# A graph-attention layer on one core: the ring of masks from two slots per sign to four

## The chip, the cores and the metric

The kernel runs on one core of one Trainium2 chip. The metric is the device time of one execution in microseconds (us), and a kernel's figure is the median of its runs. Five engines matter: TensorE (PE in the rows, its weight loads PEld), VectorE (DVE), ScalarE (ACT), GpSimd (POOL) and SyncE (SP), which issues all DMAs. Each engine works through its own list of instructions in order; where one needs the work of another, it waits on a semaphore.

## The reference

One layer of graph attention followed by a feed-forward part, over 8192 nodes of 512 features, in float32:

```python
h = _layernorm(x, ln1_g, ln1_b)
Wh = h @ W                                   # 8192 x 64
e = f_src[:, None] + f_dst[None, :]          # f_src, f_dst: Wh times the halves of a
e = jnp.where(e >= 0, e, ALPHA * e)
att = jax.nn.softmax(jnp.where(adj > 0, e, MASK_VAL), axis=1)
h_prime = att @ Wh
x = x + (h_prime @ fc_w.T + fc_b)
h2 = _layernorm(x, ln2_g, ln2_b)
m = jax.nn.gelu(h2 @ fc1_w.T + fc1_b, approximate=False) @ fc2_w.T + fc2_b
return x + m
```

`adj` is an 8192 x 8192 matrix of 0 and 1 in int32, of which about 256 MB are read. The kernel uses that exp(leaky(s+d)) is a product of a factor of the row and a factor of the column once the sign of s+d is known. So the softmax needs no exponentials of 8192 x 8192 elements, but two masks: where there is an edge and s+d is positive, and where there is an edge and it is negative.

## The kernel before

**Stages.** For about the first 128 us the kernel normalises x, projects it and prepares the factors. Then come 16 attention blocks of 512 target nodes (numbered 0 to 15 below). Each block walks over all 8192 source nodes in 32 groups `q` of two tiles of 128. The feed-forward part of earlier nodes is woven into the same 32 steps, in two halves of 16 steps `c`; its hidden tiles are numbered `h` = 0 to 7. Blocks 0 and 1 are written out; blocks 2 to 15 run in a hardware loop of two blocks per turn; two more steps without attention end the work. Block 0 also prepares the weights of the feed-forward part (on DVE, POOL and PE), and has no feed-forward work of its own.

**The chain of one group.** DVE `sign` (L702, two instructions) writes +0.5 or -0.5 into a slot of `sign_ring`, and `mask_sign` (L714) multiplies that by the adjacency tile, which SP has loaded into `adj_ring` (four slots). ACT (L522, L523) makes from it the two masks `mpos` and `mneg`. PE `attention` multiplies the masks with the weights `wpos` and `wneg` (L895, L896) and with the denominators' columns (L903), and gives the mask slot back.

**What sets the order.** Each engine's list is written out by hand; tables like `FC1_AT`, `GELU_AT`, `SPLIT_AT`, `FC2_AT` say at which step `c` a piece of the feed-forward part stands. In a step, PE does `fc2` (L965), then `fc1` (L949), then the rest, then `attention`. ACT does the masks, then the two Gelu instructions of a hidden tile (L530, L532). DVE does `mask_sign(q)`, `sign(q+1)`, then its share of the epilogue (L726 to L750) and of the second layernorm (`rows_and_stats`, L761 to L769; `normalise`, L774; `low_half`, L780), and `finish_rows` (L787) in step 15 of each half. POOL does the residual's bias (L435), the power -1/2 (L440) and the low part of the hidden tile (L445, `m_lo`), which `fc2` waits for.

**The waits around the rings.** ACT waits for `masks_free`, which PE raises at the end of `attention`:

```python
act.wait_ge(signed, ib * NQ + (q + (RA + 1)))
act.wait_ge(masks_free, ib * NQ + (q + 1))
src = sign_ring[:, q % RM, :]
act.activation(mpos[:, q % RM, :], src, ACT.Relu, scale=2.0).then_inc(masks, 1)
```

PE starts `masks_free` at `RM`, so ACT may be `RM` groups ahead of PE: the masks of group q wait for the attention of group q - 2. DVE's `sign` waits for `masks`, which starts at `2 * RM`, so the sign of group q waits for the masks of group q - 2; one constant, `RM = 2`, sets both rings. SP issues the load of an adjacency tile when the tile four groups earlier was used (`signed`).

Of the kernel before, what the change touches and what calls it, by code (L numbers as in the profile page):

```python
# [7 lines left out]
ALU = mybir.AluOpType  # L8
# [4 lines left out]
BF16 = mybir.dt.bfloat16  # L13
# [13 lines left out]
BLK = 512  # L27
# [2 lines left out]
PAIR = 2  # L30
NQ = NT // PAIR
RA = 4
RM = 2
RX = 4
SUB = 256
NS = BLK // SUB
# [39 lines left out]
def gat_layer(nc, x, adj_tiles, w, w_t, a, fc_wt, fc_b, ln1_g, ln1_b, ln2_g, ln2_b,  # L76
# [9 lines left out]
    with ctx:  # L86
        def sb(name, shape, dt):
            return ctx.enter_context(nc.sbuf_tensor(name, shape, dt))
# [4 lines left out]
        def sem(name):  # L93
            return ctx.enter_context(nc.semaphore(name))
# [14 lines left out]
        fc2_lo = sb("fc2_lo", [P, HT, D], F32R)  # L109
        mpos = sb("mpos", [P, RM, PAIR * BLK], F32R)  # L110
        mneg = sb("mneg", [P, RM, PAIR * BLK], F32R)
        h2_hi = sb("h2_hi", [P, KT, SUB], F32R)
# [22 lines left out]
        def part(start, kib):  # L135
            return arena[:, start * KIB:(start + kib) * KIB]
# [10 lines left out]
        sact = part(24, 2)[0:NT, 0:3 * P].rearrange("p (c n) -> p c n", c=3)  # L147

        adj_ring = part(0, 16).bitcast(I32).rearrange("p (r n) -> p r n", r=RA)
        sign_ring = part(16, 4).bitcast(BF16).rearrange("p (r n) -> p r n", r=RM)  # L150
        s_bc = part(20, 4).rearrange("p (r n) -> p r n", r=2)
        a_bc = part(24, 2)
        c_bc = part(26, 2)
# [36 lines left out]
        ps_wh = banks[4:6]  # L190
        ps_wa, ps_misc = banks[6:8]
        ps_dt, ps_dmax, _, ps_s = ps_t
        ps_pos, ps_neg, ps_den, ps_x = banks[0:4]
        ps_f = banks[4:6]
# [52 lines left out]
        masks = sem("masks")  # L247
# [204 lines left out]
        @block.scalar  # L452
        def _(act):

            act.sem_inc(masks, 2 * RM)
            act.sem_inc(wh_sb, 4)
            act.sem_inc(gelu_made, 2)
            act.wait_ge(consts_in, 16 * CONSTS)
# [40 lines left out]
            def high_weights(p):  # L499

                tiles = slice(p * WT, (p + 1) * WT)
                for c, wdst in enumerate((wpos, wneg)):
                    if p == 0:
                        act.wait_ge(full0_made, c + 1)
                    else:
                        act.wait_ge(full_made, 2 * (p - 1) + c + 1)
                    act.copy(wdst[:, tiles, 0:F], full[c][:, tiles, :]).then_inc(hi_copied, 1)

            def block_act(ib, par, attn, steps):

                act.activation(warm[:, 1:2], warm[:, 0:1], ACT.Gelu)
                for q in range(NQ):
                    half, c = divmod(q, HALF)
                    back, front = steps[half]
                    n = 2 * ib - 3 + half
                    if isinstance(ib, int) and ib == 0 and q in WEIGHTS_AT:
                        high_weights(WEIGHTS_AT.index(q))
                    if attn:
                        act.wait_ge(signed, ib * NQ + (q + (RA + 1)))
                        act.wait_ge(masks_free, ib * NQ + (q + 1))  # L520
                        src = sign_ring[:, q % RM, :]
                        act.activation(mpos[:, q % RM, :], src, ACT.Relu, scale=2.0).then_inc(masks, 1)  # L522
                        act.activation(mneg[:, q % RM, :], src, ACT.Relu, scale=-2.0).then_inc(masks, 1)  # L523
                    for h in range(HT):
                        if back and c == GELU_AT[h]:
                            act.wait_ge(f_ps, n * HT + (h + 2))
                            act.wait_ge(m_made, n * HT + (h + 1))
                            act.wait_ge(m_free, n * HT + (h + 1))

                            act.activation(gl[:, h % 2, :], ps_f[h % 2][:, 0:SUB], ACT.Gelu,  # L530
                                           bias=fc1_bias[:, h:h + 1])
                            act.activation(m_hi[:, h % 2, :], ps_f[h % 2][:, 0:SUB], ACT.Gelu,  # L532
                                           bias=fc1_bias[:, h:h + 1]).then_inc(gelu_made, 1)
                    for t in range(TS):
                        if front and c == HI_AT[t]:
                            act.wait_ge(xt2, n * TS + (TS + t + 2))
                            if t == 0:
                                act.wait_ge(f_ps, n * HT + (HT + 1))
                            act.copy(h2_hi[:, :, t * P:(t + 1) * P],
                                     ps_x[:, :].rearrange("p (k n) -> p k n", k=KT)).then_inc(h2hi_made, 1)  # L540

            blocks(act, block_act)


        @block.vector
        def _(dve):
# [73 lines left out]
            for i in range(3):  # L620
                for c, ddst in enumerate((den_pos, den_neg)):
                    src = bd[:, c, :] if i == 0 else cols[:, c, :]
# [3 lines left out]
                if i < 2:  # L626
                    for c, ddst in enumerate((den_pos, den_neg)):
                        src = bd[:, c, :] if i == 0 else cols[:, c, :]
# [68 lines left out]
            def sign(ib, par, q):  # L697

                dve.wait_ge(masks, ib * (2 * NQ) + (2 * q + 2))
                for u in range(PAIR):  # L700
                    j = PAIR * q + u
                    ins = dve.tensor_scalar(sign_ring[:, q % RM, u * BLK:(u + 1) * BLK], s_bc[:, par, :],  # L702
                                            negd[:, j:j + 1], 0.5, ALU.is_ge, ALU.subtract)
                ins.then_inc(sign_made, 1)
                if q == NQ - 1:
                    dve.wait_ge(sign_made, ib * NQ + NQ)
                    dve.sem_inc(s_free, 1)

            def mask_sign(ib, q):

                k = ib * NQ + q
                dve.wait_ge(sign_made, k + 1)
                dve.wait_ge(adj_in[q % RA], ib * (16 * NQ // RA) + 16 * (q // RA + 1))
                dve.scalar_tensor_tensor(out=sign_ring[:, q % RM, :], in0=adj_ring[:, q % RA, :], scalar=0.0,  # L714
                                         in1=sign_ring[:, q % RM, :], op0=ALU.is_gt, op1=ALU.mult
                                         ).then_inc(signed, 1)

            def epilogue(ib, q):
# [70 lines left out]
            def block_dve(ib, par, attn, steps):  # L789
                if attn:  # L790

                    dve.wait_ge(s_in[par], s_loads(ib, par))
                    sign(ib, par, 0)
                for q in range(NQ):
                    half, c = divmod(q, HALF)
                    back, front = steps[half]
                    n = 2 * ib - 3 + half
                    if attn:
                        mask_sign(ib, q)
                        if q + 1 < NQ:  # L800
                            sign(ib, par, q + 1)
                    if isinstance(ib, int) and ib == 0:
                        if q in WEIGHTS_AT:
                            low_weights(WEIGHTS_AT.index(q))
                        prepare(q)
                    if steps[0][1]:
                        epilogue(ib - 1, q)
                    for t in range(TS):
                        if front and c == LO_AT[t]:
                            low_half(n + 1, t)  # L810
                        if front and c == X2_AT[t]:
                            rows_and_stats(n + 1, half, t)
                        if front and c == XN_AT[t]:
                            normalise(n + 1, half, t)
                    if back and c == Y_AT:
                        finish_rows(n, half)
# [217 lines left out]
```

## Time and profile before

| what | value |
|---|---|
| time, median of 3 runs | 1907.4 us (1902.84 to 1910.76) |
| profiled execution, first to last instruction (span) | 1900.1 us |
| PE busy | 1770.1 us (93%) |
| DVE busy | 1608.9 us (85%) |
| ACT busy | 1305.2 us (69%) |
| POOL busy | 460.2 us (24%) |
| DMA queue q1 (all of the program's transfers) | 336.82 MB, 52.8% of 16 engines' span |
| one adjacency tile, issue to landing | 512 KB, 3.4 us (median of 512) |
| mean granted TensorE clock | 0.961 |

For the profiled execution the profile gives the span alone, 7.3 us less than the median. The busy time is the union of an engine's instructions; PE's is modelled at the ends and counts as busy while matmuls overlap. A wait is put down to whatever released it: `ACT mpos L522 <- PE bank L903` reads as "ACT stood idle before its mask at L522 until PE's L903 was done". A `q` behind an engine means its sequencer (a semaphore alone), and "issue" means that nothing that the profile shows was waited for.

### The profile page before, as it was taken

What the parts mean: (1) busy time and instruction counts of PE and PEld (TensorE: products, weight loads), DVE (VectorE), ACT (ScalarE), POOL (GpSimd) and SP (SyncE); (2) the same over time, 40 slices, a digit from 0 to 9 for tenths busy, and PEclk for the clock granted to TensorE, in tenths of its full rate; (3) what the DMA queues carried; (4) which work ended last, traced back from release to release, by engine and by line L of the source; (5) the groups of instructions that cost most, each with busy time, mean ns of one, the idle gap of its engine ahead of it and who ended that gap; (6) DMA issues with size and microseconds to landing.
All of it is one profiled execution on the core that took longest, in us unless ns stands there. A gap on an engine that the chain in (4) does not pass through costs nothing.

```text
span 1900.1 us, 32717 instructions
## 1 busy us (share of the span) xinstructions
PE 1770.1 (93%) x10286; PEld 1253.2 (66%) x10286; DVE 1608.9 (85%) x2404; ACT 1305.2 (69%) x1733; POOL 460.2 (24%) x414
## 2 busy tenths in 40 slices
PE   6978779999989998999999998999989998999998
PEld 6865336666666666766666666666666666666677
DVE  7869898989888998889888998889888988889831
ACT  4546567777767777777767776777767776777732
POOL 1120112222212222222222222222212122222222
PEclk9976689999999999999999999999999999999999
DMA  5515656565655555565556555565646555465510
GB/s 210 201 36 205 216 192 200 184 206 178 206 173 188 181 192 185 172 204 188 206 171 206 173 185 176 181 206 178 210 163 216 174 194 170 169 205 186 185 46 22
DMA packets 96151, 339.02 MB, mean 178 GB/s; under 512 B 11747, under 2 KB 12067, under 8 KB 93926
## 3 DMA queue, kind: packets, MB, share of 16 engines
q1 hardware_dynamic: 95974, 336.82, 52.8%
q8 instruction: 92, 1.51, 0.3%
q14 instruction: 85, 0.70, 0.1%
HBM read 319.90 MB, written 16.88 MB: 177 GB/s over the span
## 4 chain that ended last, share of the span: by engine, by line
issue 62%; POOL 15%; PE 14%; DVE 5%; ACT 2%; DMA 1%; POOLq 0%; SPq 0%; ACTq 0%; DVEq 0%; PEldq 0%
POOL m_lo L445 9%; POOL arena L435 5%; PE bank L848 3%; PE bank L949 3%; PE bank L965 3%; DVE arena L714 1%; PE bank L895 1%; DVE arena L702 1%; PE bank L834 1%; PE bank L896 1%; PE bank L903 1%; DMA arena<-in_adj_tiles 1%; DMA arena<-in_fc_wt 1%; ACT mneg L523 0%; ACT mpos L522 0%
## 5 line engine op out<-in xcount | busy, mean ns | idle before, releaser
L522 ACT ACTIVATE mpos<-arena 128x1024 fp32r<-128x1024 bf16 x512 | 542.3, 1059 | 297.1 <-PE bank L903 152.9
L714 DVE SCALAR_TENSOR_TENSOR arena<-arena 128x1024 bf16<-128x1024 int32 x512 | 674.1, 1317 | 29.6 <-DVE arena L750 4.5
L702 DVE TENSOR_SCALAR arena<-arena,negd 128x512 bf16<-128x512 f32 x1024 | 532.5, 562 | 105.5 <-ACT mneg L523 90.8
L523 ACT ACTIVATE mneg<-arena 128x1024 fp32r<-128x1024 bf16 x512 | 535.6, 1046 | 0.0
L895 PE MATMUL bank<-mpos,wpos 128*128 128x512 f32 x1024 | 458.6, 448 | 53.4 <-ACT mneg L523 28.7
L445 POOL TENSOR_TENSOR m_lo<-arena,m_hi 128x256 fp32r<-128x256 f32 x256 | 215.0, 844 | 927.0 <-ACT m_hi L532 927.0
L896 PE MATMUL bank<-mneg,wneg 128*128 128x512 f32 x1024 | 415.4, 406 | 0.0
L895 PEld LDWEIGHTS bank<-mpos,wpos 128*128 128x128 f32 x1024 | 199.5, 195 | 144.1 <-ACT mneg L523 39.9
L530 ACT ACTIVATE arena<-bank,fc_bias 128x256 f32<-128x256 f32 x256 | 118.7, 464 | 189.1 <-PE bank L949 165.2
L965 PE MATMUL bank<-fc_hi,m_hi 128*128 128x512 f32 x512 | 229.2, 448 | 11.6 <-POOL m_lo L445 10.1
L896 PEld LDWEIGHTS bank<-mneg,wneg 128*128 128x128 f32 x1024 | 200.7, 196 | 43.7 <-issue 14.4
L949 PE MATMUL bank<-h_hi,fc_hi 128*128 128x256 f32 x1024 | 180.5, 300 | 31.5 <-issue 26.9
L903 PE MATMUL bank<-mneg,den_neg 128*3 128x512 bf16 x1024 | 204.5, 396 | 0.0
L903 PE MATMUL bank<-mpos,den_pos 128*3 128x512 bf16 x1024 | 204.4, 396 | 0.0
L965 PE MATMUL bank<-fc_lo,m_hi 128*128 128x512 f32 x512 | 202.0, 394 | 0.0
L965 PE MATMUL bank<-fc_hi,m_lo 128*128 128x512 f32 x512 | 201.5, 394 | 0.0
L949 PEld LDWEIGHTS bank<-h_hi,fc_hi 128*128 128x128 f32 x1024 | 147.8, 195 | 66.6 <-issue 61.1
L903 PEld LDWEIGHTS bank<-mpos,den_pos 128*3 128x3 bf16 x1024 | 42.9, 81 | 192.6 <-issue 192.6
L440 POOL TENSOR_TENSOR rstd<-var_eps,minus_half 128x1 f32<-128x1 f32 x64 | 99.0, 1547 | 288.7 <-DVE var_eps L769 288.7
L949 PE MATMUL bank<-h_hi,fc_lo 128*128 128x256 f32 x1024 | 168.2, 288 | 0.0
L949 PE MATMUL bank<-h_lo,fc_hi 128*128 128x256 f32 x1024 | 167.5, 287 | 0.0
L965 PEld LDWEIGHTS bank<-fc_hi,m_hi 128*128 128x128 f32 x512 | 95.7, 187 | 90.4 <-issue 55.1
(112 smaller groups left out, 1854.9 us busy)
## 6 DMA issues: line engine op xcount, KB each, us to landing
arena<-in_adj_tiles SPq DMA_DIRECT2D x512, 512.0 KB, 3.4
xin<-in_x SPq DMA_DIRECT2D x16, 1024.0 KB, 4.9
arena<-in_x SPq DMA_DIRECT2D x32, 512.0 KB, 4.5
out<-arena SPq DMA_DIRECT2D x32, 512.0 KB, 4.9
arena<-sac_dram SPq DMA_DIRECT2D x49, 256.0 KB, 6.9
arena<-in_fc_wt SPq DMA_DIRECT2D x2, 2048.0 KB, 9.8
fcw<-in_fc_wt SPq DMA_DIRECT2D x2, 128.0 KB, 2.8
arena<-in_fc_b SPq DMA_DIRECT2D x1, 256.0 KB, 4.4
```

The costliest lines, as they stand in the source:

```text
L440: pool.tensor_tensor(rstd[:, t:t + 1], var_eps[:, t:t + 1], minus_half[:, t:t + 1], ALU.pow).then_inc(rstd2, 1)
L445: pool.tensor_tensor(m_lo[:, h % 2, :], gl[:, h % 2, :], m_hi[:, h % 2, :].bitcast(F32), ALU.subtract).then_inc(m_made, 1)
L522: act.activation(mpos[:, q % RM, :], src, ACT.Relu, scale=2.0).then_inc(masks, 1)
L523: act.activation(mneg[:, q % RM, :], src, ACT.Relu, scale=-2.0).then_inc(masks, 1)
L530: act.activation(gl[:, h % 2, :], ps_f[h % 2][:, 0:SUB], ACT.Gelu, bias=fc1_bias[:, h:h + 1])
L702: ins = dve.tensor_scalar(sign_ring[:, q % RM, u * BLK:(u + 1) * BLK], s_bc[:, par, :], negd[:, j:j + 1], 0.5, ALU.is_ge, ALU.subtract)
L714: dve.scalar_tensor_tensor(out=sign_ring[:, q % RM, :], in0=adj_ring[:, q % RA, :], scalar=0.0, in1=sign_ring[:, q % RM, :], op0=ALU.is_gt ...
L895: pe.matmul(ps_pos[:, :], wpos[:, j, :], mpos[:, r, cut], start=(j == 0), stop=(j == NT - 1))
L896: pe.matmul(ps_neg[:, :], wneg[:, j, :], mneg[:, r, cut], start=(j == 0), stop=(j == NT - 1))
L903: ins = pe.matmul(ps_den[o:o + 3, :], dw[:, j, :], half, start=(q == 0), stop=(q == NQ - 1), tile_position=(0, o))
L949: ins = pe.matmul(ps_f[h % 2][:, 0:SUB], wt[:, k, cut], v[:, k, :], start=(i == 0), stop=(i == 3 * KT - 1))
L965: ins = pe.matmul(ps_y[t][:, :], m[:, h % 2, cut], wt[:, h, :], start=False, stop=(h == HT - 1 and i == 2))
```

## The change

`RM`, the number of mask slots per sign, goes from 2 to 4. What the constant set for the ring of signs is now set by a new constant, `RS = 2`, so that ring and its waits stay as they were. `mpos` and `mneg` grow from 8 to 16 KiB per partition each (1024 float32 per slot), and the builder is told to set aside a dynamic DMA scratch of 1024. `pe.sem_inc(masks_free, RM)`, `r = q % RM` in `attention` and the wait at the end of a block follow the constant; their lines don't change. No instruction is added, removed or reordered.

```diff
-RM = 2
+RM = 4
+RS = 2
...
-        sign_ring = part(16, 4).bitcast(BF16).rearrange("p (r n) -> p r n", r=RM)
+        sign_ring = part(16, 4).bitcast(BF16).rearrange("p (r n) -> p r n", r=RS)
...
-            act.sem_inc(masks, 2 * RM)
+            act.sem_inc(masks, 2 * RS)
...
-                        src = sign_ring[:, q % RM, :]
+                        src = sign_ring[:, q % RS, :]
...
-                    ins = dve.tensor_scalar(sign_ring[:, q % RM, u * BLK:(u + 1) * BLK], s_bc[:, par, :],
+                    ins = dve.tensor_scalar(sign_ring[:, q % RS, u * BLK:(u + 1) * BLK], s_bc[:, par, :],
...
-                dve.scalar_tensor_tensor(out=sign_ring[:, q % RM, :], in0=adj_ring[:, q % RA, :], scalar=0.0,
-                                         in1=sign_ring[:, q % RM, :], op0=ALU.is_gt, op1=ALU.mult
+                dve.scalar_tensor_tensor(out=sign_ring[:, q % RS, :], in0=adj_ring[:, q % RA, :], scalar=0.0,
+                                         in1=sign_ring[:, q % RS, :], op0=ALU.is_gt, op1=ALU.mult
...
-    nc = bacc.Bacc("TRN2", target_bir_lowering=False, num_devices=1)
+    nc = bacc.Bacc("TRN2", target_bir_lowering=False, num_devices=1, dynamic_dma_scratch_size=1024)
```

## Rows read from the trace of the kernel before

**Rows 1.** Busy time by stretch, block 8 (us, per engine busy, PE clock, DMA):
```profile
975.80:1078.70 102.90, 100.71 (x585) 69.79 (x583) 90.60 (x131) 75.93 (x100) 26.63 (x24) 1.00 0.56 190
```
**Rows 2.** Waits of ACT and DVE, blocks 2 to 15 (us in total, times, longest):
```profile
ACT mpos L522 <- PE bank L903: 138.9, 183, 2.3
DVE arena L702 <- ACT mneg L523: 80.3, 141, 1.9
```
**Rows 3.** Waits of PE, blocks 0 and 1:
```profile
PE bank L895 <- ACT mneg L523: 28.7, 26, 4.1
```
**Rows 4.** Waits of PE, blocks 2 to 15:
```profile
PE bank L949 <- issue: 26.9, 6, 5.6
PE bank L965 <- POOL m_lo L445: 9.0, 14, 0.6
PE bank L895 <- PE bank L965: 8.0, 28, 0.3
PE bank L895 <- ACT mpos L522: 4.1, 14, 0.4
```
**Rows 5.** Timeline, block 7, group 5 (start us, us, instruction, idle before):
```profile
880.07 1.06 ACT L522 ACTIVATE mpos<-arena 128x1024 fp32r<-128x1024 bf16 x1 [1.40 <-PE bank L903]
881.03 1.04 ACT L523 ACTIVATE mneg<-arena 128x1024 fp32r<-128x1024 bf16 x1
883.27 0.79 PE L895 MATMUL bank<-mpos,wpos 128*128 128x512 f32 x1
```
**Rows 6.** Timeline, block 8, group 25, ACT and PE:
```profile
1052.87 1.05 ACT L523 ACTIVATE mneg<-arena 128x1024 fp32r<-128x1024 bf16 x1
1056.17 0.49 PE L895 MATMUL bank<-mpos,wpos 128*128 128x512 f32 x1 [0.28 <-ACT mpos L522]
```
**Rows 7.** Timeline, block 0, groups 19 to 31, DVE, ACT and PE:
```profile
201.25 0.88 DVE L702 TENSOR_SCALAR arena<-arena,negd 128x512 bf16<-128x512 f32 x2 [2.10 <-ACT mneg L523]
207.77 1.23 DVE L714 SCALAR_TENSOR_TENSOR arena<-arena 128x1024 bf16<-128x1024 int32 x1 [3.36 <-DMA arena<-in_adj_tiles]
228.54 1.06 ACT L522 ACTIVATE mpos<-arena 128x1024 fp32r<-128x1024 bf16 x1 [0.71 <-PE bank L903]
230.58 0.88 DVE L702 TENSOR_SCALAR arena<-arena,negd 128x512 bf16<-128x512 f32 x2 [0.57 <-ACT mneg L523]
233.11 0.88 DVE L702 TENSOR_SCALAR arena<-arena,negd 128x512 bf16<-128x512 f32 x2 [0.39 <-ACT mneg L523]
239.59 0.50 PE L895 MATMUL bank<-mpos,wpos 128*128 128x512 f32 x1 [0.73 <-ACT mneg L523]
241.26 0.69 DVE L726 TENSOR_TENSOR arena<-arena,bank 128x512 f32<-128x512 f32 x1 [0.81 <-PEq L908]
```
**Rows 8.** Timeline, block 1, groups 7 to 9, ACT and DVE:
```profile
263.03 1.06 ACT L522 ACTIVATE mpos<-arena 128x1024 fp32r<-128x1024 bf16 x1 [0.65 <-PE bank L903]
265.07 0.88 DVE L702 TENSOR_SCALAR arena<-arena,negd 128x512 bf16<-128x512 f32 x2 [0.51 <-ACT mneg L523]
```
**Rows 9.** Waits of DVE, block 7, 863 to 902 us: the longest total:
```profile
DVE mv L767 <- DVE stats L764: 0.3, 2, 0.2
```
**Rows 10.** Waits of DVE, block 8, 966 to 1002 us: the longest total:
```profile
DVE arena L702 <- ACT mneg L523: 2.9, 5, 1.4
```
**Rows 11.** Timeline, block 8, steps 7 to 11, ACT, DVE, POOL and PE:
```profile
999.17 0.48 ACT L530 ACTIVATE arena<-bank,fc_bias 128x256 f32<-128x256 f32 x1 [3.47 <-PE bank L949]
1001.93 1.37 DVE L702 TENSOR_SCALAR arena<-arena,negd 128x512 bf16<-128x512 f32 x2 [0.22 <-ACT mneg L523]
1002.09 0.93 POOL L445 TENSOR_TENSOR m_lo<-arena,m_hi 128x256 fp32r<-128x256 f32 x1
1009.74 1.61 POOL L440 TENSOR_TENSOR rstd<-var_eps,minus_half 128x1 f32<-128x1 f32 x1 [6.72 <-DVE var_eps L769]
1012.35 0.50 PE L965 MATMUL bank<-fc_hi,m_hi 128*128 128x512 f32 x1 [0.64 <-POOL m_lo L445]
```
**Rows 12.** Timeline, block 7, steps 6 to 10, POOL and DVE:
```profile
886.51 3.71 POOL L435 TENSOR_TENSOR arena<-arena 128x512 f32<-128x512 f32 x2
887.55 2.95 DVE L702 TENSOR_SCALAR arena<-arena,negd 128x512 bf16<-128x512 f32 x2
896.31 0.88 DVE L702 TENSOR_SCALAR arena<-arena,negd 128x512 bf16<-128x512 f32 x2
```

## The prediction, made before the changed kernel ran

> **What bounds the kernel now.** I read the page's busy times first (PE 93%, DVE 85%, ACT 69%), then the busy time by stretch. In the steady part PE is the bound: in block 8 it is busy for 100.71 of 102.90 us, DVE for 90.60 and ACT for 75.93 [rows 1]. So a wait is worth something only if it ends on PE. That is why I read the waits by engine and by stretch next, and not as one table: the change takes away ACT's wait for a mask slot, which looks large, 138.9 us in blocks 2 to 15, with 80.3 us of DVE's waiting for ACT behind it [rows 2]. But ACT waits there because PE, which is full, has not used the older masks yet.
>
> PE's own waits settle it. In blocks 2 to 15 the largest is "issue", 26.9 us in 6 pieces, one at each turn of the loop, where PE waits for nothing that another engine makes [rows 4]. Next come 9.0 us in 14 pieces for POOL's `m_lo` and 8.0 us for PE's own last matmul; only 4.1 us, 0.28 each, are put down to masks [rows 4], and those are misread: in group 25 of block 8 the masks were done at 1052.87 + 1.05 = 1053.92 and PE began at 1056.17, 2.25 us later [rows 6]. (The release named, mpos of L522, is that of the next group; behind `fc`, PE waits there for its own product.) PE does wait for masks in blocks 0 and 1, 28.7 us in 26 pieces [rows 3].
>
> **The change part by part.** It removes one dependency: the masks of group q wait for the attention of group q - 4, not q - 2. It adds no instruction, no DMA and no wait, and moves none past another in any queue, SP's and POOL's included. Only the moment can shift at which an instruction runs.
>
> *Steady blocks, the masks.* A typical place: ACT waits 1.40 us for PE before the masks of group 5, which are done at 881.03 + 1.04 = 882.07; PE takes them at 883.27 [rows 5]. They were 1.20 us early with two slots. With four they would be some 2.6 us early. Value on the path: 0. The cover is PE's own work in each step; without it the 1.40 us would count.
>
> *Block 0.* DVE sets the pace, with the preparation of the weights. Around group 19 it loses 2.10 us to ACT, which waits for PE, but at 207.77 it waits 3.36 us more for an adjacency tile that lands when it lands [rows 7]: a DVE that is earlier there waits longer. Gain up to that point: 0. Behind it ACT loses 0.71 us to PE, and DVE 0.57 and 0.39 us to ACT, 0.96 together; DVE waits for no other engine from there to the end of the block, and PE takes the last masks with an idle 0.73 us before them [rows 7]. PE's last group, and so DVE's epilogue, which waits for it at 241.26 [rows 7], come about 1.0 us earlier. Bounds: 0, and 28.7 us for all of PE's waits in both blocks [rows 3]; I take 1.0, since DVE's two rows carry it.
>
> *Block 1, first half.* ACT loses 0.65 us to PE and DVE 0.51 us to ACT [rows 8], DVE still sets the pace: 0.5 us. Bounds 0 and 0.65.
>
> *Steady blocks, the one wait of PE behind DVE.* `fc2` waits 0.64 us for `m_lo` [rows 11], 14 times, once per block [rows 4]. `m_lo` stands in POOL's list behind the power at 1009.74, which waited for DVE's variance (L769) [rows 11]. Can a DVE that is less held up bring this forward? In block 7, which follows no turn of the loop, it can't: from 863 to 902 us DVE has no wait for ACT at all, the longest total is 0.3 us for its own result [rows 9]. In block 8, which follows a turn, DVE loses 2.9 us to ACT [rows 10]. It would win these, but meets an anchor: the signs at 1001.93 need the masks of group 8, which stand in ACT's list behind the Gelu at 999.17, and that waited 3.47 us for PE's `fc1` [rows 11]. No mask slot changes this. What the earlier DVE does change is POOL: the `m_lo` at 1002.09 now runs against the pair of signs at 1001.93, which takes 1.37 us [rows 11] where a free one takes 0.88 [rows 12]. With the variance before it done up to 2.9 us sooner, that `m_lo` is over before the signs start, and the chain to the wait of `fc2` is 1.37 - 0.88 = 0.49 us shorter. In the six blocks behind a turn (the six pieces of "issue" [rows 4]) that is 6 x 0.49 = 2.9 us. Bounds: -2.9 if the clash only moves to the next instruction of that chain, and 6 x 0.64 = 3.8. I take 2.9, by the row of the free pair.
>
> *The scratch and the larger tiles.* All transfers run on one hardware queue that SP feeds, and no row shows a time that hangs on an address or on that size: 0. An adjacency load may also start earlier, with `signed`; it takes 3.4 us and is asked for four groups ahead, so this hides either way.
>
> Sum: 1.0 + 0.5 + 2.9 = 4.4 us. The profiled execution would go from 1900.1 to 1895.7 us of span; it lay 7.3 us under the median of the runs, and taken off that median the time is 1907.4 - 4.4 = **1903.0 us**, 0.2% less. What is late next is PE itself.
>
> **The rivals.**
>
> *PE's wait for POOL goes whole* in all 14 blocks: 9.0 + 1.5 = 10.5 us, 1896.9. For it: the wait is short, and everything before it on ACT may move forward by 1 to 2 us. Against it: block 7, where DVE has no wait to lose and PE's wait is the same size. Chance 9%.
>
> *The masks are what PE lacks in blocks 0 and 1*: all 28.7 us go, 1878.7. Against it: DVE's own work and the adjacency tile at 207.77 [rows 7]. Chance 3%. The Trainium skill (Perfetto Trace Analysis, Optimization Strategy) says that a gap repeating on the engine that should be saturated can mean too few buffers; here the repeating gaps that the ring makes stand on ACT, which has time to spare, and those on PE name another cause.
>
> *Slower: POOL and DVE collide more often.* With four slots ACT's Gelus come up to 1.40 us earlier [rows 5], and so POOL's `m_lo` and bias; these block DVE. One clash costs a pair of signs 0.49 us, and behind the bias add of 3.71 us a pair takes 2.95, which is 2.07 more than free [rows 12]. In the first half of a block DVE has no slack [rows 9], so a clash more lengthens PE's wait for `m_lo` one for one. One more per block: 14 x 0.49 = 6.9 us, less the 1.5 of blocks 0 and 1, 1912.8; two: 14 x 0.98 = 13.7, 1919.6. It decides against the kernel from 1.5 / 14 = 0.11 us per block, and passes 0.5% from (9.5 + 1.5) / 14 = 0.79. Against it: the clashes are there already, and moving one mostly trades it. Chance 10% for one, 7% for two. The Trainium skill (SBUF — State Buffer, Who interferes with whom) says that the two engines share a port pair under an exclusive lock, held for a whole instruction, and that issue order decides who blocks; the 2.95 us agree with it.
>
> *Nothing happens on PE's path*, the deeper ring fills and stands: 1907.4. Chance 20%.
>
> **How the numbers follow.** 51% for the forecast, whose own range is 1899 to 1908; 20, 9, 3, 10 and 7% for the rivals. What this kernel can tell from no change is about 0.5%, 9.5 us: faster is the first two rivals, 0.12; slower two clashes per block, 0.07; the rest, 0.81, is within. The range, 1895 to 1912.5, holds the forecast, the case of nothing and most of the first rival and of one clash, and leaves out the masks of block 0 and two clashes.
>
> **What would show it.** ACT's 138.9 us of waiting for PE should fall well below half, and DVE's 80.3 with it, while PE's busy time by block stays. PE's wait for masks in blocks 0 and 1 should stay near 27 us. The wait for `m_lo` should stay near 0.64 in blocks like 7 and shrink in those like 8; the pair of signs there should take 0.88. The prediction is wrong if a block like 7 or 8 changes by over 0.8 us, or if blocks 0 and 1 together change by over 5.

## The result: 1896.05 us, 0.6% faster

With four slots per sign the kernel takes 1896.05 us (median of 8 runs, 1891.76 to 1899.22); the kernel before, run beside it, takes 1908.98 (8 runs, 1902.72 to 1916.15). The ratio is 0.9937, with a 95% interval of 0.9916 to 0.9958. The forecast was 1903.0 with a range of 1895 to 1912.5. The time is inside the range and the sign is right, but the change is past the 0.5% for which I gave "faster" a chance of only 0.12. The profiled execution took 1897.32 us with a span of 1895.5; forecast was a span of 1895.7. That agreement is luck in part, as the table of parts below shows.

In the kernels with four slots the lines of the profile stand one higher than before: the signs are L703, the masks L523 and L524, `m_lo` L446, attention L896 and L897, `fc1` L950, `fc2` L966, `fc` L928. First the page's busy times after:

```profile
PE 1772.9 (94%) x10286; PEld 1256.2 (66%) x10286; DVE 1580.4 (83%) x2404; ACT 1300.1 (69%) x1733; POOL 478.3 (25%) x414
```

PE does the same work in the same busy time, to 3 us. DVE is 28.5 us less busy and POOL 18.1 us more. Neither got other instructions, so their instructions run against each other at other moments (an inference; the clashes shown below are a few of them).

ACT's other waits before, blocks 2 to 15 (waiter, what for, us in total, times, longest):

```profile
ACT arena L530 <- PE bank L949: 127.4, 49, 4.9
ACT mpos L522 <- DVE arena L714: 92.1, 51, 3.1
```

Waits of ACT and DVE after, blocks 2 to 15:

```profile
ACT mpos L523 <- DVE arena L715: 171.8, 115, 6.0
ACT arena L531 <- PE bank L950: 165.5, 50, 5.7
...
ACT mpos L523 <- PE bank L904: 2.0, 1, 2.0
...
DVE arena L703 <- ACT mneg L524: 67.9, 50, 2.5
```

The last ACT row answers to the 138.9 us of [rows 2]: the wait for a mask slot is as good as gone. It didn't become free time. Before, ACT waited 92.1 us for DVE's finished signs, now 171.8; for PE's `fc1` 127.4, now 165.5. With the 138.9 these made 358.4 us; now the three make 339.3. DVE's wait for ACT fell from 80.3 to 67.9 us only, in 50 pieces in place of 141: what is left are the long ones.

PE's waits after, blocks 0 and 1:

```profile
PE bank L896 <- ACT mneg L524: 26.7, 21, 5.7
```

and in blocks 2 to 15:

```profile
PE bank L950 <- issue: 25.2, 6, 4.5
PE bank L896 <- PE bank L966: 8.1, 28, 0.3
PE bank L966 <- POOL m_lo L446: 6.3, 14, 0.7
PE bank L896 <- PE bank L928: 4.0, 14, 0.3
```

Against [rows 4] two rows differ beyond "issue". The wait for `m_lo` fell from 9.0 to 6.3 us. And the 4.1 us that stood against the masks (`ACT mpos`) now stand, at 4.0 us in the same 14 pieces, against PE's own `fc`: the row of before was a misreading, as the prediction said, and no mask wait of PE is left in blocks 2 to 15 to be removed.

**Where the time went.** I cut each profile at PE's first mask product of blocks 0, 2 and 15. "Opening" is what lies before the first cut, where PE uses no masks; "even" and "odd" are the blocks 2 to 14 and 3 to 13, each odd one with the turn of the loop that follows it. For two slots these are the means of three profiles (the kernel before twice, and the larger tiles with two slots in use), for four slots of the changed kernel's three.

| part | two slots, us | four slots, us | change | forecast |
|---|---|---|---|---|
| opening | 134.7, 135.3, 143.5 | 135.3, 143.5, 137.7 | none to be told | 0 |
| blocks 0 and 1 | 207.6 | 206.2 | -1.4 | -1.5 |
| even blocks | 720.0 | 717.2 | -2.8 | -2.9 |
| odd blocks with turns | 651.5 | 649.5 | -2.0 | 0 |
| block 15 and tail | 186.2 | 186.0 | -0.2 | 0 |
| behind the opening | 1765.4 (1765.1 to 1765.6) | 1759.0 (1757.7 to 1760.2) | -6.4 | -4.4 |

So behind the opening the changed kernel is 6.4 us faster, 0.34% of the whole time. The two ranges there lie 5 us apart, and each is under 3 us wide.

### The profile page after: what moved, and what is told of

Same layout as the page of the kernel before. It is cut to its first block, busy times and chain, and to the rows that moved or that the text cites. A ratio compares the mean times of both kernels' runs of the same rounds, so it can differ in the third digit from the quotient of the medians.

```text
span 1895.5 us, 32717 instructions
## 1 busy us (share of the span) xinstructions
PE 1772.9 (94%) x10286; PEld 1256.2 (66%) x10286; DVE 1580.4 (83%) x2404; ACT 1300.1 (69%) x1733; POOL 478.3 (25%) x414
## 4 chain that ended last, share of the span: by engine, by line
issue 61%; POOL 16%; PE 13%; DVE 7%; DMA 1%; ACT 1%; POOLq 0%; SPq 0%; ACTq 0%; DVEq 0%; PEldq 0%
POOL m_lo L446 10%; POOL arena L436 5%; PE bank L849 3%; PE bank L950 3%; PE bank L966 3%; DVE arena L715 2%; DVE arena L703 2%; POOL rstd L441 2%; PE bank L835 1%; PE bank L896 1%; PE bank L897 1%; DMA arena<-in_adj_tiles 1%; DMA arena<-in_fc_wt 1%; PE bank L904 1%; PE bank L928 0%
## 5 line engine op out<-in xcount | busy, mean ns | idle before, releaser
L523 ACT ACTIVATE mpos<-arena 128x1024 fp32r<-128x1024 bf16 x512 | 542.6, 1060 | 233.8 <-DVE arena L715 227.0
L703 DVE TENSOR_SCALAR arena<-arena,negd 128x512 bf16<-128x512 f32 x1024 | 518.7, 548 | 89.7 <-ACT mneg L524 73.0
L524 ACT ACTIVATE mneg<-arena 128x1024 fp32r<-128x1024 bf16 x512 | 536.9, 1049 | 0.0
L896 PE MATMUL bank<-mpos,wpos 128*128 128x512 f32 x1024 | 460.1, 449 | 51.2 <-ACT mneg L524 26.7
L446 POOL TENSOR_TENSOR m_lo<-arena,m_hi 128x256 fp32r<-128x256 f32 x256 | 232.7, 914 | 872.2 <-ACT m_hi L533 872.2
L897 PE MATMUL bank<-mneg,wneg 128*128 128x512 f32 x1024 | 416.8, 407 | 0.0
L896 PEld LDWEIGHTS bank<-mpos,wpos 128*128 128x128 f32 x1024 | 200.8, 196 | 141.8 <-ACT mneg L524 57.7
L966 PE MATMUL bank<-fc_hi,m_hi 128*128 128x512 f32 x512 | 229.4, 448 | 7.6 <-POOL m_lo L446 7.4
L897 PEld LDWEIGHTS bank<-mneg,wneg 128*128 128x128 f32 x1024 | 201.5, 197 | 43.8 <-issue 14.4
L950 PE MATMUL bank<-h_hi,fc_hi 128*128 128x256 f32 x1024 | 180.5, 300 | 30.1 <-issue 25.2
L966 PE MATMUL bank<-fc_lo,m_hi 128*128 128x512 f32 x512 | 202.2, 395 | 0.0
L966 PE MATMUL bank<-fc_hi,m_lo 128*128 128x512 f32 x512 | 201.4, 393 | 0.0
L950 PEld LDWEIGHTS bank<-h_hi,fc_hi 128*128 128x128 f32 x1024 | 147.9, 195 | 65.1 <-issue 59.6
L950 PE MATMUL bank<-h_lo,fc_hi 128*128 128x256 f32 x1024 | 168.6, 288 | 0.0
L950 PE MATMUL bank<-h_hi,fc_lo 128*128 128x256 f32 x1024 | 168.5, 288 | 0.0
L966 PEld LDWEIGHTS bank<-fc_hi,m_hi 128*128 128x128 f32 x512 | 95.7, 187 | 85.5 <-issue 52.7
```

Of the source, the lines that this page charges most:

```text
L446: pool.tensor_tensor(m_lo[:, h % 2, :], gl[:, h % 2, :], m_hi[:, h % 2, :].bitcast(F32), ALU.subtract).then_inc(m_made, 1)
L703: ins = dve.tensor_scalar(sign_ring[:, q % RS, u * BLK:(u + 1) * BLK], s_bc[:, par, :], negd[:, j:j + 1], 0.5, ALU.is_ge, ALU.subtract)
L896: pe.matmul(ps_pos[:, :], wpos[:, j, :], mpos[:, r, cut], start=(j == 0), stop=(j == NT - 1))
L897: pe.matmul(ps_neg[:, :], wneg[:, j, :], mneg[:, r, cut], start=(j == 0), stop=(j == NT - 1))
L950: ins = pe.matmul(ps_f[h % 2][:, 0:SUB], wt[:, k, cut], v[:, k, :], start=(i == 0), stop=(i == 3 * KT - 1))
L966: ins = pe.matmul(ps_y[t][:, :], m[:, h % 2, cut], wt[:, h, :], start=False, stop=(h == HT - 1 and i == 2))
```

## The experiments

Theory A: PE does lack masks in the steady blocks, hidden in the profile. Theory B: the terms of the prediction, two early ones in blocks 0 and 1 and the clash of POOL and DVE behind the turns. Others (the layout, POOL's clash as a lever of its own) come up with their runs. Ratios are against the kernel before, run beside each.

**The kernel before, once more** (no edit).

> The kernel before, unchanged, for a second profiled execution. The profiled execution of before had a span of 1900.1 us, some 7 us under what its median of 1909.0 would give, while the change moved the profiled spans by only 4.6 us and the medians by 12.9. Theory A (the ordinary execution of before holds waits of PE for masks that the profiled one happened not to hold, and four slots absorb them): blocks 2 to 15 of this profile show PE waiting for masks, several us in all, or ACT behind late adjacency tiles. Theory B (the executions of before differ in something that the ring does not touch, such as the clock or the 4 to 6 us of issue at the turns of the loop, and the profiled one was a low draw): the profile shows longer turns or longer stretches at the low clock, PE's waits for masks in blocks 2 to 15 stay at nothing, and the 12.9 us of the medians are partly chance. Time in both: 1903 to 1915.

1906.01 us (10 runs), ratio 1.0019 (0.9992 to 1.0046); behind the opening 1765.6 us, where the first profile had 1765.4. With two slots that part of a profile repeats to half a microsecond, which makes it the better measure here.

**The larger tiles and the small scratch alone**, with two slots in use.

```diff
-        mpos = sb("mpos", [P, RM, PAIR * BLK], F32R)
-        mneg = sb("mneg", [P, RM, PAIR * BLK], F32R)
+        mpos = sb("mpos", [P, 2 * RM, PAIR * BLK], F32R)
+        mneg = sb("mneg", [P, 2 * RM, PAIR * BLK], F32R)
...
-    nc = bacc.Bacc("TRN2", target_bir_lowering=False, num_devices=1)
+    nc = bacc.Bacc("TRN2", target_bir_lowering=False, num_devices=1, dynamic_dma_scratch_size=1024)
```

> The tiles of four slots and the smaller scratch, with the ring left at two slots: only addresses and the scratch are those of the changed kernel. Theory A and the prediction (the ring does it): same as before, 1903 to 1914, ratio 0.998 to 1.002. Rival C (the addresses or the scratch carry part of the gain): 1896 to 1903, ratio 0.994 to 0.997.

1906.3 us (12 runs), ratio 0.999 (0.9969 to 1.0011), and 1765.1 us behind the opening. Layout and scratch are nothing, as forecast. Its profile has a span of 1908.6 all the same, 8.5 us above that of before. The whole of it is in the opening, which the ten microseconds from 30 to 40 show (stretch, length, then busy time and instructions of PE, its weight loads, DVE, ACT, POOL, the granted clock, DMA share, GB/s). Before:

```profile
30.00:40.00 10.00, 9.24 (x84) 8.78 (x83) 8.45 (x25) 5.65 (x12) 2.02 (x2) 1.00 0.45 142
```

The larger tiles:

```profile
30.00:40.00 10.00, 9.62 (x49) 9.22 (x49) 5.01 (x14) 3.35 (x6) 1.01 (x1) 1.00 0.30 107
```

PE is as busy and its granted clock is full in both, but it gets through 49 matmuls in place of 84. This is no mark of the tiles: a profile of the changed kernel had an opening of 143.5 too, and the four-slot run with the two-slot pace early one of 150.3. It comes and goes with the execution.

**The ring at work in one half of the kernel only.** Two edits of the changed kernel, which hold the masks to the pace of two slots by a later count: the first from block 2 on, the second in blocks 0 and 1 (these two are written out, so there `ib` is a plain integer).

```diff
-                        act.wait_ge(masks_free, ib * NQ + (q + 1))
+                        act.wait_ge(masks_free, ib * NQ + (q + (1 if isinstance(ib, int) else 3)))
```

> The other half: four slots act in blocks 0 and 1 alone, and blocks 2 to 15 keep the pace of two. By the prediction blocks 0 and 1 together take about 206.0 us in place of 207.5, all looped blocks show the wait of 0.64 us for m_lo, and the stretch from PE's first product to the end is 1763 to 1764. Rival: the gain of blocks 0 and 1 is chance of the clock's low stretches there, and the two blocks take 207 or more. Time: 1900 to 1910.

```diff
-                        act.wait_ge(masks_free, ib * NQ + (q + 1))
+                        act.wait_ge(masks_free, ib * NQ + (q + (3 if isinstance(ib, int) else 1)))
```

> The changed kernel with the pace of two slots in the blocks written out (0 and 1): ACT's wait there asks for two groups more, so that four slots act in blocks 2 to 15 alone. The prediction priced blocks 0 and 1 at 1.5 us and the six blocks behind a turn at 2.9: here the stretch from PE's first product to the end should be 1761 to 1762, against 1760.2 with four slots throughout and 1765.4 with two, blocks 0 and 1 together 207.5 as before, and the wait for m_lo short in blocks 4, 6, ... 14. Time: 1893 to 1902.

Deep in blocks 0 and 1 alone: 1903.66 us (10 runs), ratio 0.9979 (0.9957 to 1.0001); blocks 0 and 1 take 205.8 us, the even blocks 720.1 and the odd ones 653.2. Deep from block 2 on: 1899.95 us (10 runs), 0.9963 (0.994 to 0.9986); 208.0, 717.3 and 647.7. In blocks 0 and 1 and in the even blocks each half brings its own gain and nothing of the other's. The totals behind the opening don't add up like that: 1765.4 us with the ring deep in blocks 0 and 1 alone, no gain at all where 1763 to 1764 were expected, and 1759.1 with it deep from block 2 on, the whole gain where 1761 to 1762 were expected. The difference lies in the odd blocks with their turns, which take 653.2 and 647.7 us; more on these below. PE's waits from block 2 on, first with the ring deep in blocks 0 and 1 alone, then from block 2 on:

```profile
PE bank L966 <- POOL m_lo L446: 8.9, 14, 0.6
```

```profile
PE bank L966 <- POOL m_lo L446: 6.2, 14, 0.7
```

The wait for `m_lo` shrinks with the ring in the steady blocks, and not with the ring in blocks 0 and 1. The changed kernel itself, run twice more:

> The changed kernel, unchanged, for a second profiled execution. Three profiled executions with two slots took 1765.4, 1765.6 and 1765.1 us from PE's first mask product to the end, and 134.7, 135.3 and 143.5 us ahead of it; the changed kernel took 1760.2 and 135.3. Theory B (the stretch ahead of the blocks, which holds no masks, varies by chance and the ring gives about 5 us and no more): 1759 to 1761 again behind the first product, and the differences between runs lie ahead of it. Theory D (the blocks of the changed kernel vary too, and are faster in most runs than in the profiled one): 1750 to 1757 behind the first product. Time in both: 1891 to 1899.

> The changed kernel a third time, for the size of the gain. Behind PE's first mask product the profiled executions differ by 5.2 to 6.5 us (1765.1 to 1765.6 with two slots, 1759.1 and 1760.2 with four), the medians of the runs by 12.9 (ratio 0.9937) and, in the second comparison, by 7.6 (0.9951). Theory B (5 to 6 us, and the rest the chance of the stretch ahead of the blocks): ratio 0.996 to 0.998. Theory D (the unprofiled runs gain more than the profiled ones): 0.994 to 0.995 a third time.

1901.76 us, ratio 0.9951 (0.9925 to 0.9976), and 1896.87, 0.9957 (0.9937 to 0.9976); behind the opening 1759.1 and 1757.7 us. The first median lies above the 1891 to 1899 expected, and the second ratio just above theory D's 0.994 to 0.995 and below theory B's 0.996. Over three comparisons the mean ratio is 0.9948, about 9.9 us, of which the profiles show 6.4.

**The clash of POOL and DVE removed by hand.** A place in `SPLIT_AT` sets the step at which `m_lo` of one column is due. One step earlier for the fifth of the eight is enough to take it out of the pair of signs that it runs against; I did this with two slots and with four.

```diff
-SPLIT_AT = (2, 4, 5, 5, 8, 12, 12, 12)
+SPLIT_AT = (2, 4, 5, 5, 7, 12, 12, 12)
```

> The kernel before (two slots) with the low part of hidden tile 4 made in step 7 in place of 8 on POOL, so ahead of the first power -1/2 and some 2 us sooner: the clash with the pair of signs goes without any deeper ring. The prediction priced that clash at 0.49 us of PE's wait for m_lo, and gave the four slots 2.9 us for removing it in six blocks. If the price holds, the signs take 0.88 in place of 1.37 in all 14 looped blocks, PE's wait for m_lo falls from 0.64 to about 0.15 in each, and the loop takes 14 x 0.49 = 6.9 us less: 1364 to 1366 from block 2 to block 15 against 1371.1 to 1371.8. Rival: POOL's power comes later and DVE's normalise waits for it, or the clash moves: 1369 to 1373, wait for m_lo 0.5 to 0.7.

> The same move in the changed kernel. If the four slots gained in the blocks behind a turn only by removing this clash, those blocks gain nothing more here (717.2 to 717.5 for the seven even ones less 0.5 for block 2), and the odd blocks, where the clash stayed, gain 0.49 each: the loop takes 7 to 8 x 0.49 = 3.4 to 3.9 us less than the 1366.8 to 1368.1 of the changed kernel. Rival (the four slots do something else in the even blocks): they get faster by more than 1 us in all.

With two slots: 1902.81 us (10 runs), ratio 0.9987 (0.9967 to 1.0008), nothing from block 2 on (1371.8 us to block 15, where before had 1371.7). With four: 1891.35 us (4 runs), 0.9925 (0.9906 to 0.9945), and 1361.8 us for that stretch, 3.5 to 6.3 less than the changed kernel's three profiles; 0.8 to 1.3 of it is in the even blocks (716.2). One edit, two answers. With two slots 6.9 us were expected and nothing came; with four it came to more than the 3.4 to 3.9 expected. PE's wait for `m_lo` from block 2 on says the same, first with two slots:

```profile
PE bank L965 <- POOL m_lo L445: 8.9, 14, 0.6
```

then with four:

```profile
PE bank L966 <- POOL m_lo L446: 2.4, 14, 0.2
```

Block 7 shows why. The timeline with two slots (start, length, instruction, idle before it):

```profile
900.38 0.73 POOL L445 TENSOR_TENSOR m_lo<-arena,m_hi 128x256 fp32r<-128x256 f32 x1 [1.71 <-ACT m_hi L532]
...
902.23 0.88 DVE L702 TENSOR_SCALAR arena<-arena,negd 128x512 bf16<-128x512 f32 x2
...
905.11 1.06 ACT L522 ACTIVATE mpos<-arena 128x1024 fp32r<-128x1024 bf16 x1 [0.87 <-PE bank L903]
...
907.15 0.88 DVE L702 TENSOR_SCALAR arena<-arena,negd 128x512 bf16<-128x512 f32 x2 [0.39 <-ACT mneg L523]
...
912.64 0.50 PE L965 MATMUL bank<-fc_hi,m_hi 128*128 128x512 f32 x1 [0.63 <-POOL m_lo L445]
```

The clash is gone: `m_lo` ends at 901.11, and the signs at 902.23 take 0.88 us. But now the masks at 905.11 wait 0.87 us for a slot, and the next signs 0.39 us for these masks. The chain reaches `fc2` as late as ever, 0.63 us. The blocks behind a turn do the same; block 8 with two slots:

```profile
1010.90 0.88 DVE L702 TENSOR_SCALAR arena<-arena,negd 128x512 bf16<-128x512 f32 x2
...
1015.82 0.88 DVE L702 TENSOR_SCALAR arena<-arena,negd 128x512 bf16<-128x512 f32 x2 [0.39 <-ACT mneg L523]
...
1021.31 0.50 PE L965 MATMUL bank<-fc_hi,m_hi 128*128 128x512 f32 x1 [0.63 <-POOL m_lo L445]
```

Block 7 again, with four slots:

```profile
889.61 0.88 DVE L703 TENSOR_SCALAR arena<-arena,negd 128x512 bf16<-128x512 f32 x2
...
891.78 1.06 ACT L523 ACTIVATE mpos<-arena 128x1024 fp32r<-128x1024 bf16 x1 [0.17 <-DVE arena L715]
...
894.05 0.87 DVE L703 TENSOR_SCALAR arena<-arena,negd 128x512 bf16<-128x512 f32 x2
```

The masks wait for nothing but the signs themselves, and the signs that follow wait for nothing. In all 14 blocks clash and slot stand side by side, each long enough to hide that the other is gone. Behind a turn the changed kernel removes both. In the odd blocks it removes only the wait for a slot, and the clash stays, as its block 7 shows:

```profile
892.76 1.38 DVE L703 TENSOR_SCALAR arena<-arena,negd 128x512 bf16<-128x512 f32 x2
...
893.05 0.80 POOL L446 TENSOR_TENSOR m_lo<-arena,m_hi 128x256 fp32r<-128x256 f32 x1
```

**A later `m_lo` made early**, as a way to the whole wait for POOL: the sixth step of that list, from 12 to 10, with four slots and with two.

```diff
-SPLIT_AT = (2, 4, 5, 5, 8, 12, 12, 12)
+SPLIT_AT = (2, 4, 5, 5, 8, 10, 12, 12)
```

> The changed kernel with the low part of hidden tile 5 made in step 10 in place of 12 on POOL, ahead of the second power -1/2. The prediction's reading is that PE's wait of 0.64 us for m_lo, which four slots shortened only in blocks behind a turn, is set by POOL's order. If so, that wait goes in all 14 looped blocks: 8 x 0.64 + 6 x 0.16 = 6.1 us less than the changed kernel, about 1890, and PE's busy time stays. Rival: the wait moves to the next fc2 (tile 6, whose low part still stands in step 12) or the power comes later and holds up the second layernorm: 1894 to 1900.

> The same move of the low part of hidden tile 5 in the kernel before, with two mask slots. If the wait for m_lo and the ring act independently, this kernel gains the whole 14 x 0.64 = 9.0 us on its own: about 1900, ratio 0.995, and less is left for the ring (some 1.5 us of blocks 0 and 1). Under theory A, that the ring also absorbs waits for masks, it gains less than the ring does: 1900 to 1909 and the difference to the four-slot version of the same move stays 8 us or more.

With four slots: 1889.27 us (6 runs), ratio 0.9909 (0.9888 to 0.993), the fastest of all here and below both kernels. With two: 1895.11 (7 runs), 0.9932 (0.991 to 0.9953). PE's waits from block 2 on have no row for POOL left in either. With four:

```profile
PE bank L950 <- issue: 25.1, 6, 4.4
PE bank L896 <- PE bank L966: 8.2, 27, 0.4
```

With two:

```profile
PE bank L949 <- issue: 28.4, 6, 5.8
PE bank L895 <- PE bank L965: 8.0, 28, 0.3
```

Behind the opening they take 1749.6 and 1754.9 us. With two slots about 1900 us and a ratio of 0.995 were expected, and some 1.5 us left for the ring; both came out larger. Two things follow. The wait of 9.0 us for POOL, where PE pays it, is worth about as much as its row says: 1765.4 - 1754.9 = 10.5 us, with the turns in it, which change from run to run. And with that wait gone the even blocks are alike at either depth (714.5 us with two slots, 714.7 with four): the 2.8 us that the ring brought there were a part of this wait and no second gain. What four slots still bring on top, 5.3 us, is 2.6 in blocks 0 and 1 and 2.7 from there to block 15, all of that in the odd blocks with their turns: PE's idle "issue" there is 28.4 us with two slots and 25.1 with four, as the rows show.

## Why the prediction was right, and where it fell short

**PE's steady need for masks: right.** 138.9 us of ACT's waiting went and PE's busy time stayed. Theory A would have had to show shorter blocks throughout; the even ones lost 0.4 us each, and the odd ones, their turns taken off, nothing.

**Blocks 0 and 1: right.** 1.4 us where 1.5 were forecast. PE's wait for masks went from 28.7 to 26.7 us [rows 3]; it is paid to DVE. The step that I argued for the adjacency tile can be read in DVE's waits of these blocks after:

```profile
DVE arena L715 <- DMA arena<-in_adj_tiles: 7.9, 1, 7.9
```

It was 3.36 us [rows 7]: DVE came earlier and waited longer. With the ring deep from block 2 on alone it is 3.4 us again.

**The clash in the blocks behind a turn: right in size and place, with half of the reason.** 2.8 us where 2.9 were forecast. The prediction priced the clash alone. Taken away alone, with two slots, it brings nothing in these blocks either (720.3 us for the even blocks, where two slots had 720.0): a wait for a slot stands behind it. The 2.8 us need both gone, which the deeper ring happens to do there; that the sum came out is luck in this point. The profile after has it cleanest in block 10, DVE, POOL and PE:

```profile
1210.05 0.74 POOL L446 TENSOR_TENSOR m_lo<-arena,m_hi 128x256 fp32r<-128x256 f32 x1
...
1210.91 0.88 DVE L703 TENSOR_SCALAR arena<-arena,negd 128x512 bf16<-128x512 f32 x2 [1.24 <-ACT mneg L524]
...
1220.85 0.50 PE L966 MATMUL bank<-fc_hi,m_hi 128*128 128x512 f32 x1 [0.16 <-POOL m_lo L446]
```

`m_lo` is over at 1210.79, before the signs start; they take 0.88 us, and `fc2` waits 0.16 in place of the 0.64 of [rows 11]. DVE still waits for ACT at the anchor, the Gelu, and longer than before (1.24 us, against 0.22 in [rows 11]), because it now comes earlier. Block 8, on which the prediction rested, came out half: its signs take 1.02 us, since the end of `m_lo` still reaches into them.

```profile
999.74 0.74 POOL L446 TENSOR_TENSOR m_lo<-arena,m_hi 128x256 fp32r<-128x256 f32 x1
1000.13 1.02 DVE L703 TENSOR_SCALAR arena<-arena,negd 128x512 bf16<-128x512 f32 x2 [0.78 <-ACT mneg L524]
...
1010.21 0.50 PE L966 MATMUL bank<-fc_hi,m_hi 128*128 128x512 f32 x1 [0.30 <-POOL m_lo L446]
```

The block starts at 974.0 here and at 975.8 before, so these signs start 26.1 us into the block in both: the anchor stood, and only POOL moved, by about 0.5 us. Of the 14 waits for `m_lo` the five of blocks 4, 6, 10, 12 and 14 are 0.16, that of block 8 is 0.30, the rest near 0.64. Which of the two waits can be read from the second sign of the pair of [rows 11]:

```profile
1002.33 0.97 DVE L702 TENSOR_SCALAR arena<-arena,negd 128x512 bf16<-128x512 f32 x1
```

The first sign takes 0.49 us, as it does alone. The second takes 0.97 in place of 0.48: `m_lo`, which runs until 1003.02, started before it, and it ends 0.28 us after `m_lo`. `m_lo` itself takes 0.93 us beside the pair and 0.74 alone. The Trainium skill (SBUF — State Buffer, Who interferes with whom) speaks of an exclusive lock on the ports that the two engines share, held for a whole instruction by whichever issues first. These rows agree with it.

**The turns of the loop: a term put at nothing.** The prediction gave the odd blocks and the turns nothing. Inside the odd blocks this holds: the wait for `m_lo` stays at 0.64. But the stretch from an odd block's start to the next block's is 2.0 us shorter in all, and block 7 with its turn goes from 108.46 to 107.53 us (means of the three profiles), past the 0.8 that the prediction named as a sign that it is wrong. The time went at the turns. PE's clock falls to its lower level behind each of them, for 6.8 us or for 3.4. With the pace of two slots in the steady blocks (five profiles, 30 turns: the three of the table, the ring deep in blocks 0 and 1 alone, and the clash removed) 2 of 30 are of the short kind (periods of 108.0 and 108.1 us); with four (the changed kernel three times, and the ring deep from block 2 on) 8 of 24, and these eight are the periods of 107.3 to 107.7 us. The third profile of the changed kernel has both kinds, here an odd block and its turn of the usual length, and one of the short ones (columns as above; the clock is the column before the last two):

```profile
657.70:766.30 108.60, 102.83 (x583) 72.18 (x583) 95.57 (x139) 78.42 (x103) 29.04 (x25) 0.97 0.55 187
1289.30:1396.60 107.30, 101.87 (x583) 71.18 (x584) 94.19 (x138) 77.35 (x102) 28.51 (x25) 0.98 0.55 185
...
759.00:762.00 3.00, 0.98 (x4) 0.99 (x5) 2.97 (x7) 2.00 (x2) 0.00 (x0) 0.73 0.50 168
762.00:765.00 3.00, 3.00 (x16) 3.00 (x15) 2.97 (x5) 0.89 (x3) 0.00 (x0) 0.50 0.06 18
765.00:768.00 3.00, 3.00 (x16) 2.26 (x14) 2.96 (x5) 3.00 (x5) 1.16 (x2) 0.64 0.96 324
...
1390.00:1393.00 3.00, 0.65 (x3) 0.66 (x4) 3.00 (x6) 1.93 (x2) 0.00 (x0) 0.80 0.25 79
1393.00:1396.00 3.00, 3.00 (x19) 3.00 (x19) 2.94 (x5) 0.63 (x3) 0.00 (x0) 0.63 0.26 101
1396.00:1399.00 3.00, 3.00 (x19) 1.84 (x18) 3.00 (x5) 3.00 (x6) 1.16 (x2) 1.00 0.76 221
```

The fence has two periods, then three stretches around the turn of each. PE stood idle there for 4.28 and 3.94 us ("issue"), and starts again at the lower of its two clock levels (0.50 granted, 1.2 GHz). Read as a mix of 0.50 and 1.00, the three clocks of the first turn make 1.6 + 3.0 + 2.2 = 6.8 us at the lower level, those of the second 1.2 + 2.2 + 0 = 3.4.

Take each turn's idle time off its period, and the periods of the long kind last 104.33 us with two slots (28 of them, on average) and 104.34 with four (16): the odd blocks' own work gained nothing, as forecast. Those of the short kind are about 0.85 us shorter (103.49 with four). So the 2.0 us of the table are about 1.0 of idle time ("issue" is 25.8 us on average with two slots and 24.8 with four) and about 0.9 of clock (2 short ones in 18 turns against 5 in 18). Whether the ring brings either isn't shown. One program has both kinds of turn; with the later `m_lo` made early, half of the turns are short at either depth; and "issue" overlaps, 24.1 to 25.2 us with four slots in the profiles counted and 25.0 to 27.9 with two. What speaks for a part of the ring is that idle times of 5.6 to 5.8 us come in 5 of the 36 turns profiled with two slots and in none of the 36 with four, where the longest is 4.5; no run here shows why.

**DVE's wait for ACT: wrong.** I said it would fall well below half, with ACT's. It fell from 80.3 to 67.9 us. The anchor that I named for one step (signs that need masks which stand behind a Gelu, which waits for PE) is what holds DVE in general. Of the 141 waits before, 54 weren't behind a Gelu, 39.0 us, and these are gone; the 87 behind one were 41.3 us, and now all 50 are behind one, 67.9 us. It cost the sum nothing, as PE doesn't pay it.

**The chance: too narrow.** The sum was 4.4 us and behind the opening 6.4 came out, short by the 2.0 of the odd blocks with their turns. The measured difference is larger still, 12.9 us in the first comparison and about 9.9 over three. The profiles show 6.4 of it, and some 3.5 stay open. Openings of 134.7 to 150.3 us whatever the kernel spread wider than the effect and can shift medians of 8 to 12 runs, but they aren't likely to be all of it. The fastest unprofiled execution of the changed kernel had a span of 1889.2 us; if it opened no faster than 134.7, it took at most 1754.5 behind the opening (an estimate), less than the 1757.7 to 1760.2 of its profiles. With two slots in use the fastest span is 1898.9, so at most 1764.2, close to the profiles' 1765.1. Two of the three ratios are within the 0.5% that I held for what this kernel can tell; with a true gain of 0.34% or more, "faster" deserved more than 0.12. The profiled span, 1895.5 against 1895.7, hides the miss: the opening of that one execution was 0.6 us longer than the one I subtracted from.

## What to carry to other kernels

- A deeper ring pays only where the engine that sets the end waits for what the ring holds. Here it took 137 us of one wait from an engine with time to spare, most of which that engine now waits for others, and the parts that the runs tie to the ring are 4.4 us (1.4 in blocks 0 and 1, 2.8 in the even blocks, 0.2 at the end); follow each wait to the full engine before pricing it.
- Two stalls of like length can stand side by side in one step: removing one (the clash alone, 0.9987) tells nothing of what it is worth once the other is gone (1361.8 us from block 2 to block 15, where the ring alone had 1365.3 to 1368.1). Where a removal brings nothing, look for what became late in its place, and try the pair.
- Cut the profile at an event that every variant has and compare parts. The part that holds the change repeated to 0.5 us with two slots and to 2.5 with four, where medians of one kernel differed by several.

## What the runs showed that I had not expected

- The opening took 135.3, 137.7 and 143.5 us in three executions of one program, and 134.7 to 150.3 over all that were profiled: in the slow ones, for 20 to some 35 us from 20 us on, PE gets through some 47 matmuls in 10 us in place of 83, at the full granted clock and nearly the same busy time. DMA then moves about 106 GB/s in place of 142 to 193.
- At a turn of the loop PE loses time twice: 3.9 to 5.8 us of idle "issue", and then 3.4 or 6.8 us at the lower clock level. An odd block with its turn takes about 108.5 us, an even one 102.5 to 102.9.
- With the ring alone, and not one instruction more, POOL's busy time rose by 18.1 us and DVE's fell by 28.5. Beside the bias add in block 7 the pair of signs takes 1.90 us where it took 2.95 [rows 12], and `mask_sign` ahead of it 2.12 where it took 1.56.
